# Layer 1's weights loaded once into buffers that chunk 0 leaves free, and the write-back of the bf16 weights moved from chunk 0 into chunks 1 to 3

**Profiler page.** The page is one execution under the profiler, slowest core; times in us unless marked ns, Lnnn a source line. Parts: engine busy times, 40 slices in busy tenths (PEclk is TensorE's granted clock), DMA queues, the critical chain, the costliest instruction groups (busy, mean ns, idle before and its releaser), DMA issues.

```text
span 1947.0 us, 25839 instructions; the slowest of 8 cores (1927.9 to 1947.0 us)
## 1 busy us (share of the span) xinstructions
PE 1789.1 (92%) x8894; PEld 828.4 (43%) x8894; DVE 728.3 (37%) x1247; ACT 520.8 (27%) x775; POOL 258.5 (13%) x585
## 2 busy tenths in 40 slices
PE   2836688999999999999999999999999999999986
PEld 1312233544444444444444444444444444444432
DVE  2113443353433533353433433354433433354233
ACT  1213111423223322333223322332223322332123
POOL 2010021100111011100110011200110010200012
PEclk9977899999999999999999999999999999999988
DMA  8997879434433444434434444433534444433401
GB/s 223 197 223 216 193 208 237 152 130 152 157 124 136 157 138 155 151 131 145 158 114 146 152 134 154 162 131 130 177 115 147 152 130 157 148 119 122 156 14 43
DMA packets 49373, 291.36 MB, mean 150 GB/s; under 512 B 5856, under 2 KB 6240, under 8 KB 26208
## 3 DMA queue, kind: packets, MB, share of 16 engines
q1 hardware_dynamic: 42336, 251.98, 37.5%
q0 software_dynamic: 4032, 27.26, 9.1%
q10 hardware_dynamic: 2880, 10.49, 1.6%
HBM read 272.93 MB, written 44.04 MB: 163 GB/s over the span
## 4 chain that ended last, share of the span: by engine, by line
PE 81%; DMA 11%; DVE 4%; issue 2%; ACT 1%; POOL 1%; SPq 0%; DVEq 0%; POOLq 0%; ACTq 0%
PE ps L530 30%; PE ps L483 16%; PE ps L591 14%; PE ps L420 6%; PE ps L576 5%; DMA tg<-wlT 4%; DMA tg<-guid 3%; PE ps L457 3%; PE ps L401 3%; PE ps L347 2%; DMA ring<-w_d 1%; DMA onesb<-ones 1%; DVE bst L640 1%; PE ps L452 1%; PE ps L448 1%
## 5 line engine op out<-in xcount | busy, mean ns | idle before, releaser
L530 PE MATMUL ps<-xn0T,ring 128*128 128x512 bf16 x3072 | 701.3, 386 | 53.3 <-ACT sgt L993 47.6
L530 PEld LDWEIGHTS ps<-xn0T,ring 128*128 128x128 bf16 x3072 | 301.8, 99 | 423.8 <-issue 81.0
L483 PE MATMUL ps<-xn0T,ring 128*128 128x512 bf16 x1536 | 339.8, 381 | 4.5 <-DMA ring<-b_kvr 3.2
L591 PE MATMUL ps<-ring,h 128*128 128x512 bf16 x1536 | 336.7, 379 | 2.9 <-DMA ring<-w_d 2.6
L793 DVE TENSOR_TENSOR h<-ps,sgt 128x512 bf16<-128x512 f32 x192 | 132.5, 690 | 535.4 <-PE ps L530 357.9
L993 ACT ACTIVATE sgt<-ps 128x512 bf16<-128x512 f32 x192 | 114.4, 596 | 467.3 <-PE ps L530 431.5
L483 PEld LDWEIGHTS ps<-xn0T,ring 128*128 128x128 bf16 x1536 | 149.4, 98 | 181.4 <-issue 8.5
L591 PEld LDWEIGHTS ps<-ring,h 128*128 128x128 bf16 x1536 | 149.0, 98 | 180.0 <-issue 4.3
L576 PE MATMUL ps<-ring,trs 128*128 128x512 bf16 x512 | 114.8, 383 | 3.0 <-DMA ring<-w_o 3.0
L420 PE MATMUL ps<-wl_tern,xn1T 128*128 128x512 bf16 x512 | 117.3, 383 | 0.0
L635 DVE TENSOR_TENSOR t<-kvs,g 128x512 bf16<-128x512 bf16 x64 | 26.8, 419 | 227.8 <-ACT g L931 227.8
(11 more groups left out here) (119 smaller groups left out, 1296.3 us busy)
## 6 DMA issues: line engine op xcount, KB each, us to landing
ring<-b_gu SPq DMA_DIRECT2D x84, 1024.0 KB, 4.9
ring<-b_kvr SPq DMA_DIRECT2D x56, 768.0 KB, 4.7
ring<-b_d SPq DMA_DIRECT2D x42, 1024.0 KB, 5.5
out<-tg SPq DMA_DIRECT2D x32, 512.0 KB, 6.7
ring<-b_o SPq DMA_DIRECT2D x14, 1024.0 KB, 5.5
ring<-w_gu POOLq DMA_DIRECT2D x12, 1024.0 KB, 14.5
b_gu<-ring SPq DMA_DIRECT2D x12, 1024.0 KB, 12.4
xa<-x SPq DMA_DIRECT2D x16, 512.0 KB, 7.5
```

Source lines behind the costliest of these rows:

```text
L483: m = e.matmul(ps[:, KVR_BANKS[n % 6], :], wv[:, k, i, :], xn0T[:, i, :], start=(i == 0), stop=(i == DB - 1))
L530: m = e.matmul(ps[:, (2 * hb + k) % 4, :], wv[:, hb % 2, k, i, :], xn0T[:, i, :], start=(i == 0), stop=(i == DB - 1))
L591: m = e.matmul(ps[:, j, :], h_sb[:, 8 * v + b, j * 128:(j + 1) * 128], wv[:, b, :], start=(v == 0 and b == 0), stop=(v == 2 and b == 7))
```

**Old kernel.**

- time before, median of 3 runs (range): 1954.14 us (1952.81 to 1955.71)
- the profiled execution's own time: 1948.72 us
- its span (slowest core; all cores): 1947.0 us (1927.9 to 1947.0)
- TensorE busy: 1789.1 us, 92% of the span
- granted clock, mean of each core: 0.971 to 0.977
- DRAM read, written by one core: 272.93 MB, 44.04 MB
- a casting load of 1 MB of bf16, issue to landing (median): 14.5 us
- a write-back of 1 MB: 12.4 us
- a plain load of 1 MB of bf16 in chunks 1 to 7: 4.9 to 5.5 us

**Reference program.**

```python
# layer 0, per batch element: x is 4096 x 1024
xn = layernorm(x)
k, v, r = xn @ Wk.T, xn @ Wv.T, sigmoid(xn @ Wr.T)          # Wk, Wv, Wr: f32 1024 x 1024
kv = k * v                                                   # scan over the 4096 tokens:
#   wkv_t = state + exp(time_first) * kv_t ; state = exp(-exp(time_decay)) * state + kv_t
s = (r * wkv) @ Wo.T
h = silu(xn @ w_gate.T / 127) * (xn @ w_up.T / 127)          # w_gate, w_up: int32 3072 x 1024
g = silu(h @ w_down.T / 127)                                 # w_down: int32 1024 x 3072
x = x + s * g
# layer 1
xn = layernorm(x)
# differences of neighbouring tokens, normed; windows of 8 of them; softmax of their cosines with
# the 512 guidance rows; a weighted sum of both -> s
s = trajectories(xn, guidance)                               # guidance: f32 512 x 1024
scale = max(mean(abs(weight)), 1e-5)                         # weight: f32 1024 x 1024
w_ternary = clip(round(weight / scale), -1, 1)
x = x + s * silu(xn @ (w_ternary * scale).T)
```

**Change tried.** It has three parts. In chunk 0 nothing is written back: the casting loads are repeated in chunk 1 for all four buffers of the ring, in chunk 2 for three and in chunk 3 for one (`BF_FROM` is the first chunk in which a buffer takes its units from the bf16 copy), and each buffer's seven units are written back in the last chunk that still casts it (buffer 0 in chunk 1, buffers 1 and 2 in chunk 2, buffer 3 in chunk 3). So 84 casting loads are made in place of 28, and 28 write-backs as before. GpSimd's work for the norms and for layer 1 is placed between the casts that it now issues in chunks 1 to 3. Second, the guidance rows and layer 1's weight are loaded once, by SyncE, into tiles of their own: `tg`, and the memory of `xn1T`, `xb`, `eT` and `dif`, which chunk 0 doesn't use; x of chunk 1 is loaded into `xb` only as its tiles are used up. Third, at the start the identity has its own semaphore and comes through ScalarE's queue, one cast in place of four is issued ahead of the first normalization, and the exponentials of the decay follow the first evictions.

```diff
+
+
+    BF_FROM = (2, 3, 3, 4)
+
     def wait_landed(e, c, u):
-        if c == 0:
-            e.wait_ge(cl[u % NR], 16 * (u // NR + 1))
+        s = u % NR
+        if c < BF_FROM[s]:
+            e.wait_ge(cl[s], 16 * (7 * c + u // NR + 1))
         else:
-            e.wait_ge(ld[u % NR], 16 * (7 * (c - 1) + u // NR + 1))
+            e.wait_ge(ld[s], 16 * (7 * (c - BF_FROM[s]) + u // NR + 1))
+
+    def wait_written_back(e, c, u):
+
+        s = u % NR
+        if c == BF_FROM[s] - 1 and u >= NR:
+            e.wait_ge(wb[s], 16 * (u // NR))
+        elif c == BF_FROM[s] and u < NR:
+            e.wait_ge(wb[s], 16 * 7)
 
...
-    def prep_src(k):
-        if k < 4:
-            return guid_d[k * 128:(k + 1) * 128, :]
-        i = (k - 4) % 8
-        return wlT_d[i * 128:(i + 1) * 128, :]
+    xn1_flat = _r(xn1T[:], "p b t -> p (b t)").bitcast(F32)
+    eT_flat = _r(eT[:], "p b t -> p (b t)").bitcast(F32)
+    dif_flat = _r(dif[:], "p a d -> p (a d)").bitcast(F32)
+    guid_st = [tg[0][:], tg[1][:], xn1_flat[:, 0:D], xn1_flat[:, D:2 * D]]
+    wl_st = [xbuf[1][:, j, :] for j in range(NT)] + [eT_flat[:, 0:D], eT_flat[:, D:2 * D],
+                                                     dif_flat[:, 0:D], dif_flat[:, D:2 * D]]
...
+        def write_back(c, u):
+            if 0 <= c and c == BF_FROM[u % NR] - 1:
+                dst, cols = unit_bf(u)
+                wait_landed(e, c, u)
+                e.dma_start(out=dst, in_=ring[u % NR][:, 0:cols]).then_inc(wb[u % NR], 16)
+
         for j in range(NT):
             load_x(0, j)
-        for dst, src in ((identb[:], ident_d), (tdc[:], td_c), (tfc[:], tf_c), (mcat[:], mcat_d),
-                         (mfirst[:], mfirst_d), (onesb[:], ones_d)):
+        for dst, src in ((tdc[:], td_c), (tfc[:], tf_c), (mcat[:], mcat_d), (mfirst[:], mfirst_d), (onesb[:], ones_d)):
             e.dma_start(out=dst, in_=src).then_inc(q["consts"], 16)
+        for gi in range(GB):
+            wait_consumed(e, gi + 2)
+            e.dma_start(out=guid_st[gi], in_=guid_d[gi * 128:(gi + 1) * 128, :]).then_inc(q["gu_in"], 16)
+        for i in range(DB):
+            wait_consumed(e, 6 + i // 2)
+            e.dma_start(out=wl_st[i], in_=wlT_d[i * 128:(i + 1) * 128, :]).then_inc(q["wl_in"], 16)
         for j in range(NT):
+            e.wait_ge(q["wl_d"], j + 1)
             load_x(1, j)
-        for u in range(NU):
-            dst, cols = unit_bf(u)
-            wait_landed(e, 0, u)
-            e.dma_start(out=dst, in_=ring[u % NR][:, 0:cols]).then_inc(wb[u % NR], 16)
         for c in range(1, NCH):
             for u in range(NU):
-                src, cols = unit_bf(u)
-                if c == 1 and u < NR:
-                    e.wait_ge(wb[u], 16 * 7)
-                wait_consumed(e, c * NU + u - NR)
-                e.dma_start(out=ring[u % NR][:, 0:cols], in_=src).then_inc(ld[u % NR], 16)
+                if c >= BF_FROM[u % NR]:
+                    src, cols = unit_bf(u)
+                    wait_written_back(e, c, u)
+                    wait_consumed(e, c * NU + u - NR)
+                    e.dma_start(out=ring[u % NR][:, 0:cols], in_=src).then_inc(ld[u % NR], 16)
+                write_back(c if u >= 2 else c - 1, (u - 2) % NU)
                 if u in (15, 18, 21, 24):
                     i = (u - 15) // 3
                     store(4 * (c - 1) + i)
...
-        def cast(u):
+        def cast(c, u):
+            s = u % NR
+            if c >= min(NCH, BF_FROM[s]):
+                return
             _, cols = unit_bf(u)
-            if u >= NR:
-                wait_consumed(e, u - NR)
-                e.wait_ge(wb[u % NR], 16 * (u // NR))
-            e.dma_start(out=ring[u % NR][:, 0:cols], in_=unit_in(u)).then_inc(cl[u % NR], 16)
+            wait_consumed(e, c * NU + u - NR)
+            wait_written_back(e, c, u)
+            e.dma_start(out=ring[s][:, 0:cols], in_=unit_in(u)).then_inc(cl[s], 16)
+
+        def first_cast(u):
...
+        def window_stats(c):
+
+            if c > 0:
+                e.wait_ge(q["den_mm"], c)
+                e.wait_ge(q["mg_d"], 4 * c)
                 e.tensor_copy(w5[:, 0:1], w5[:, NT:NT + 1])
-            e.wait_ge(q["m2_a"], 4 * c)
+            e.wait_ge(q["m2_a"], 4 * (c + 1))
             fence(e.tensor_scalar(pv_[:], m2[:], 1e-24, None, ALU.max))
             rsqrt(inv[:], pv_[:], NT, None)
             e.tensor_tensor(mag[:], pv_[:], inv[:], ALU.mult).then_inc(q["mag_p"], 1)
             fence(e.tensor_scalar(pa_[:], m2[:], 1e-12, None, ALU.is_gt))
             fence(e.tensor_tensor(inv[:], inv[:], pa_[:], ALU.mult))
             e.tensor_scalar(esc[:], inv[:], 2.0, None, ALU.mult)
-            e.wait_ge(q["w_a"], c)
+            e.wait_ge(q["w_a"], c + 1)
             fence(e.tensor_tensor(c1s[:], inv[:], w5[:, 1:NT + 1], ALU.mult))
             e.tensor_scalar(c2s[:], w5[:, 1:NT + 1], 0.4, None, ALU.mult)
             e.tensor_scalar(c1s[:], c1s[:], 0.6, None, ALU.mult).then_inc(q["st_p"], 1)
 
-        def ug(c):
-            for i in range(NT if c > 0 else 0):
-                t = 4 * (c - 1) + i
-                e.wait_ge(q["tg_d"], t + 1)
-                e.tensor_tensor(tg[t % 2][:], tg[t % 2][:], xtile(c - 1, i), ALU.add).then_inc(q["x2_p"], 1)
-
+        def last_add(c, i):
+            t = 4 * c + i
+            e.wait_ge(q["tg_d"], t + 1)
+            e.tensor_tensor(tg[t % 2][:], tg[t % 2][:], xtile(c, i), ALU.add).then_inc(q["x2_p"], 1)
+
+        def guidance_norms():
+            e.wait_ge(q["gsq_a"], 4)
+            fence(e.tensor_scalar(pv_[:], gn2[:], 1e-16, None, ALU.max))
+            rsqrt(ginv[:], pv_[:], GB, "ginv_p")
+
+        first_cast(0)
         e.memset(mhalf[:], -0.5)
         e.memset(w5[:], 0.0).then_inc(q["ppre"], 1)
         e.wait_ge(q["ppre"], 1)
-        for u in range(NR):
-            cast(u)
         for j in range(NT):
             ln0_rstd(0, j)
-        for u in range(NR, NU):
-            if 12 <= u < 16:
-                gi = u - 12
-                e.wait_ge(q["gsq_a"], gi + 1)
-                fence(e.tensor_scalar(pv_[:, 0:1], gn2[:, gi:gi + 1], 1e-16, None, ALU.max))
-                rsqrt(ginv[:, gi:gi + 1], pv_[:, 0:1], 1, "ginv_p")
-            cast(u)
-            if u == 23:
-                for j in range(NT):
-                    ln0_rstd(1, j)
-        for c in range(1, NCH + 1):
-            kvr(c)
-            ug(c)
-            if c + 1 < NCH:
-                for j in range(NT):
-                    ln0_rstd(c + 1, j)
+            if j > 0:
+                first_cast(j)
+        for c in range(NCH):
+            for u in range(NU):
+                if c > 0:
+                    if u == 0:
+                        for j in range(NT):
+                            ln1_rstd(c - 1, j)
+                    elif u == 5:
+                        window_stats(c - 1)
+                    elif u >= 10 and u < 20 and u % 3 == 1:
+                        last_add(c - 1, (u - 10) // 3)
+                elif u == 10:
+                    guidance_norms()
+                if u == 20 and c + 1 < NCH:
+                    for j in range(NT):
+                        ln0_rstd(c + 1, j)
+
+                cast(c + (u + NR) // NU, (u + NR) % NU)
+        for j in range(NT):
+            ln1_rstd(NCH - 1, j)
+        window_stats(NCH - 1)
+        for i in range(NT):
+            last_add(NCH - 1, i)
 
 
     def pe(e):
...
+                    if 8 <= hb < 12:
+                        gi = hb - 8
                         e.wait_ge(q["gnrm_d"], gi + 1)
                         if gi >= 2:
                             e.wait_ge(q["gt_ev"], gi - 1)
                         else:
                             e.wait_ge(q["x0_ev"], gi + 3)
                         flip(gi % 2, lambda b: xnt[gi % 2][:, b * 128:(b + 1) * 128], "g_tp")
-                    elif hb == 13:
+                    elif hb == 15:
                         e.wait_ge(q["gt_ev"], 4)
...
                     if h2 == 0 and c + 1 < NCH:
                         x0_flip(c + 1, v)
 
-        e.wait_ge(q["consts"], 96)
+        e.wait_ge(q["ident"], 16)
...
-                e.wait_ge(stg[gi % 2], 16 * (gi // 2 + 1))
-                e.tensor_copy(guidb[:, gi, :], tg[gi % 2][:])
-                e.wait_ge(q["ginv_p"], gi + 1)
+            if 6 <= hb < 10:
+                gi = hb - 6
+                if gi == 0:
+                    e.wait_ge(q["gu_in"], 16 * GB)
+                e.tensor_copy(guidb[:, gi, :], guid_st[gi])
+                e.wait_ge(q["ginv_p"], 1)
                 if gi >= 2:
                     e.wait_ge(q["g_tp"], gi - 1)
                 else:
                     e.wait_ge(q["x0_tp"], gi + 3)
-                e.tensor_scalar(xnt[gi % 2][:], tg[gi % 2][:], ginv[:, gi:gi + 1], None, ALU.mult
+                e.tensor_scalar(xnt[gi % 2][:], guid_st[gi], ginv[:, gi:gi + 1], None, ALU.mult
                                 ).then_inc(q["gnrm_d"], 1)
-            elif hb == 12:
+            elif hb == 14:
```

(116 more changed lines are left out.)

**Estimate beforehand.** The prediction took the casting queue to bound chunk 0 after the change, and TensorE the kernel from chunk 1 on. Chunk 0's 107 us gain less 23 given back is 84, so 1954 becomes 1870 us, range 1838 to 1905.

**Effect.** New time over old: 0.9644, so faster.

The changed kernel takes 1884.92 us (median of 4; 1882.48 to 1886.33) against 1954.08 us (median of 4; 1952.81 to 1955.71): a ratio of 0.9644, 95% interval 0.9628 to 0.9661, or 69 us less. The forecast was 1870 us with a range of 1838 to 1905. In some executions the cores of one die run at a lower granted clock and take longer; times and ratios here are of executions without that, and where the profiled one had it, a core of the other die is read.

The account below looks back on a forecast made before the run.

Parts of the forecast that it names:

- That chunk 0 was held by the DMA engines and by waits for layer 1's tiles, and that both would go: Chunk 0: TensorE's waits of 48 us for ScalarE and 13 us for the sum, and 79 us of write-backs, go.
- the end of chunk 0: Chunk 0, bounded by the casting queue: 177 us casts, 30 other loads, 10 to 20 start; ends near 228, 107 earlier.
- What is given back in chunks 1 to 3: Later chunks, with casts beside write-backs: 15 us lost in chunk 1, 8 in chunk 2, nothing in chunk 3.
- The start: Start of chunk 0: TensorE's 33 us wait for the start constants is among the waits the change takes away.
- The strongest way to the other side: Casts mixed with write-backs keep chunk 0's old pace: chunk 1 loses 60 to 90 us, chunk 2 some 40; about 1965.

**Why the prediction was right, and where its sum was off.**

The kernel went from 1954.1 to 1884.9 us (ratio 0.9644, interval 0.9628 to 0.9661), 69 us less, where 84 us less was forecast.

**The main cause** is that the write-backs left chunk 0, which the DMA engines held. With the write-backs alone put back into chunk 0, the tiles' loads now issued between them, the kernel took 0.9885 of the time before in place of 0.9644, 47 us more: chunk 0 grew from 223.8 to 291.0 us at a DMA share of 0.94, its DMA work from 192 to 274 us, and chunks 1 to 3 got back 19.6 us. Part of the 67 us in chunk 0 may be that later issue of the tiles (TensorE's wait for them grew from 27.8 to 57.1 us); no run separates the two. Loading layer 1's tiles once, in place of the chain through two buffers, is worth 27 us (0.9781 with the old way put back alone), and the start 12 us (0.9705). These add up to more than 69 us, so the parts lean on each other: with the write-backs in chunk 0 the new tiles and start together shortened that chunk from 297.0 to only 291.0 us.

**That chunk 0 was held by the DMA engines and by waits for layer 1's tiles, and that both would go**: right in kind for the engines, and only in part for the tiles. The rival, that the tiles' waits alone were the bound, would have left chunk 0 at 225 to 240 us with its write-backs, and it took 291. TensorE's twelve waits for ScalarE, which the tiles held up, were 47.6 us and are one of 27.8; its wait for the weight's sum was 13.5 us and is 0.7.

**The step that was mis-sized is the end of chunk 0**: forecast near 228 us, 107 us earlier; measured 250.3 us, 85.5 us earlier. The forecast took the DMA time of the casts, 177 us, plus 30 us for the bytes of x, guidance and weight, plus 10 to 20 us of start, as if the engines were full from then on and the order of transfers didn't matter. The work was nearly right: up to 250.3 us it was 216 us (a share of 0.89 in the first 26.5 us and 0.86 in the rest), 9 more than the 207. But the engines stood for the other 34 us. The eight tiles of the weight were issued from 65 us on, beside the casts, and the last landed at 129 us; TensorE stood 27.8 us. Then the ring was full, and the DMA engines stood at 0.47 for the next 29 us (131 to 160 us).

The tiles' landing follows from their turns more than from their bytes. Between 66 and 100 us the casting queue moved 613 packets and the plain queue 617. From their shares a casting packet takes 76.4% x 34 us x 16 / 613 = 0.68 us and a plain one of 4 KB 0.21 us; 1024 packets on 16 engines are 64 turns of 0.89 us, 57 us, and 64 us were measured from the first issue to the last landing. With an eighth of the bytes in the same number of packets, 64 turns of 0.79 us are 51 us; 55 us were measured, and TensorE still waited 21.7 us. With the same bytes in half the packets, and in three transfers in place of eight (32 turns of 1.09 us, 35 us; measured 38.5 us), the wait went, chunk 0 ended at 229.3 us, within 2 us of the forecast, and the kernel took 0.9541 of the time before. So the forecast for chunk 0 fits a kernel that doesn't have this wait, though not for quite its reason: there TensorE was busy for 189 of chunk 0's 201 us at a DMA share of 0.94, so TensorE and the DMA engines were both near full, and not the casting queue alone. The Trainium skill says, in "DMA: Bandwidth & Descriptors", "Queues, rings and completion order", that an engine goes round-robin between the queues that have work, a whole packet from each; the counts of 613 to 617 and 504 to 504 agree, if the profile's packets are the page's, which no run shows.

Doing the work that needs the tiles later didn't help: with ScalarE's sums of absolute values moved four of the gate and up phase's 24 steps later, the time was 0.9630 of before, not to be told from 0.9644, with a wait of 25.7 us. While TensorE went on using units, casts went on taking every other turn (607 packets to 605), and the last tile came 54.2 us after its issue in place of 42.0.

**What is given back in chunks 1 to 3**: forecast 15 and 8 us, 23 in all; measured 10.0, 6.4 and 2.6, 19 in all. So 4 us too much here hid a part of the 21.5 us missed in chunk 0, and that is luck. Chunk 1's DMA work was forecast at 209 us and measured at 215 (0.94 of 228.4). The forecast set it against a chunk of 232 us; a steady one is 220.5, so the margin was half of what it took it for, and the loss was still only 10 us. Of the 10 us, 4.9 are waits for a cast in the output and down phases, 2.5 a wait for a tile normalized with GpSimd's result, and 1.7 a longer time for the same matmuls of the k, v, r phase, where the granted clock was 0.97; the rest isn't assigned.

**The start**: the forecast counted the 33 us wait for constants among what goes. It gave 12 us, since behind the constants stood the first tile of x (12.6 us to land) and its normalization, for which TensorE now waits 18.7 us. With the old start put back the kernel was 12 us slower and chunk 0 as long: the four buffers of the ring filled, and the DMA engines then stood at 0.42 until the first matmul and 0.55 after it.

**The strongest way to the other side**, that casts mixed with write-backs keep chunk 0's old pace in chunk 1 and cost 60 to 90 us there, did not come about: chunk 1 took 10.0 us more. It holds a quarter of the write-backs and chunk 2 a half, and layer 1's own work stretches TensorE's demand over 220 us; that these are the reasons is argued and no run tests it.

**What to carry to other kernels.**

A chunk that reads its weights in a wide type and writes them back in a narrow one can be the only DMA-bound stretch of a kernel. Reading the wide type again where the engines stand at 0.42 cost 348 us of all 16 engines' time in casts (27.9% of 1883.7 us less 9.1% of 1947.0 us), of which 120 us came back in plain loads no longer made. It cost 19.6 us of the kernel's time and bought 67 us.

Sum DMA time by queue, but for a transfer that others wait for beside a busy queue count packets: in three kernels here its landing was about its packets per engine times the time of a pair of packets, its own and one of the other queue's (57, 51 and 35 us against 64, 55 and 38.5). Longer rows, so fewer packets, were worth 20 us; fewer bytes or a later use were worth nothing that could be told from noise.

Once a ring of four units is full the DMA engines idle (0.42 and 0.55 after the late start, 0.47 after the wait), and here TensorE's pace then left no room to catch up: a start 12 us later made the kernel 12 us slower.

**What the runs showed of the hardware.**

- Two queues with work moved packets one for one in four kernels: 613 and 617, 607 and 605, 687 and 685, 504 and 504 in 34 us, with plain packets of 3.6, 3.7, 1.3 and 7.8 KB on average. When the casting queue ran out, the counts parted (87 and 210 in 6 us).
- 64 KB spread over 128 rows took 32.1 us to land beside casting loads, 512 KB in as many rows 39.2 us (medians of eight, issued together or behind one another); 2 MB in rows of 16 KB, moved in packets of about 8 KB, took 19.4 us.
- A casting load took somewhat more engine time beside write-backs. In chunk 0, its share times the chunk's length per MB of bf16 was 6.1 to 6.2 us in four kernels without write-backs there (6.15 in the changed one), and 6.5 and 6.9 us in the two with them; in the changed kernel's chunks 1 and 2 it was 6.7 and 6.8 us. Over the whole span the two kernels hardly differ: 6.5 us before (9.1% of 1947.0 us for 27.26 MB), 6.4 us after (27.9% of 1883.7 us for 81.79 MB).
- The granted clock was 0.54 between 104 and 131 us, while TensorE stood, and 0.90 in the 29 us after it; with the wait gone chunk 0's mean was 0.98 in place of 0.93.
